# Two wide attentions of a four-layer network on one core: VectorE looks two tiles ahead, and GpSimd subtracts the maximum in the first

## The chip, the core and the metric

The kernel runs on one core of a Trainium2 chip. Its engines work side by side, each through its own program in order, and meet only at semaphores: TensorE (PE; its weight loads are shown apart as PEld), VectorE (DVE), ScalarE (ACT), GpSimd (POOL) and SyncE (SP), which here issues most DMAs. The metric is the device time of one execution in microseconds (us), and lower is better. Small times are in nanoseconds (ns) where marked.

## What is computed

The reference runs four layers over x of 4 x 512 rows of 256 numbers. Each adds a gated cross-attention over 64 context rows per batch, then a gated feed-forward. That makes eight stages, 0 to 7: the even ones are attentions, the odd ones feed-forwards. The change touches stages 0 and 6, the two wide attentions, with 16 heads of 64:

```python
# stage 0
sim  = einsum('bhid,bhjd->bhij', qh, kh) * scale
sim  = where(mask, -finfo.max, sim)
attn = softmax(sim, axis=-1)
out  = einsum('bhij,bhjd->bhid', attn, vh) -> @ Wo + bo
# stage 6
attn = einsum('bhnd,bhsd->bhns', q, k) * scale
attn = clip(attn, -11.0, 11.0)
attn = softmax(attn, axis=-1)
```

Stage 1, behind stage 0, quantises its weights to integers (`round(w / scale)`, clipped); this is the other work that the change moves.

## The kernel before

x stays on the chip as 16 tiles of 128 rows, in four blocks of four tiles; block b is batch b. `NT` is 16, `TB` is 4, `NB` is 4. For both wide attentions, `fold16` (or its spread form for stage 6) has folded the query weights into the keys and the output weights into the values. So one tile needs only these steps:

1. scores on TensorE (`scores`, L661): the transposed normalised tile times the keys, 128 x 1024 into one of two PSUM buffers `sh`. 1024 is 16 heads by 64 keys;
2. VectorE `shift(i)`: in stage 0 mask (L1628, PSUM to `prob[i % 2]` in SBUF), a maximum per head (L1631) and its subtraction (L1633), with a drain between them; in stage 6 a clamp alone (L1636);
3. ScalarE `exps(i)`: the exponential in place (L1245);
4. VectorE `normalise(i)`: sum per head (L1641), reciprocal (L1643), product in place (L1645);
5. TensorE transposes the probabilities in two halves into `pt` (L631), ScalarE copies each half to `probT` (L1182), and TensorE multiplies with the values into `ob` (L661);
6. VectorE adds the result to x (`add`, L1552).

There are two buffers `prob`, one `probT`, two `pt`, two `sh` and two `ob`. Each engine's order is written out by hand.

TensorE in tile i takes the transposes of i, the scores of i+2, the product of i. In the third tile of a block (j == 2) it first transposes the normalised x of the next block (`norm_T`, shown as pt<-ident,xn), which waits for `ln_done` from VectorE's `norm_next` (L1511); ScalarE copies that to `xnT` (L1194 in stage 0, L1191 in stage 6). In stage 0 the last block has no such step; in stage 6 it has one for stage 7.

VectorE in the step of tile i takes: `shift(i+1)`, `add(i-1)`, after the last tile of a block the statistics of x (`norm_stats`, L1496 to L1505) and, in stage 0, its extremes (L1618), then `normalise(i+1)`, and at j == 1 `norm_next`. In the last block of stage 6 that waits for `raw_split`, which GpSimd counts up as it splits weights of stage 7 (L603, L551), one split behind the rstd of each block.

ScalarE in the step of tile i takes: `exps(i+1)`, the two copies of tile i, and at j == 1 the copies of `norm_T`.

GpSimd, while stage 0 runs, turns 14 pieces of the weights of stage 1 into integers (`to_int`, L510, L512, L514; twelve pieces of 256 columns, two of 704) and takes the power -0.5 that gives `rstd` of each block (`block_rstd`, L491). Eight pieces come ahead of the first of these `block_rstd`, then two after each. TensorE waits for all 14 pieces (`q_int`) behind the attention.

Of the kernel before, what the change touches and what calls it, by code (L numbers as in the profile page):

```python
# [24 lines left out]
ALU = mybir.AluOpType  # L25
# [72 lines left out]
def layers_kernel(nc, I, out):  # L98
    ctx = ExitStack()
    with ctx:  # L100
# [3 lines left out]
        def sem(name):  # L104
            return ctx.enter_context(nc.semaphore(name))
# [196 lines left out]
        ln_var, ln_rstd, ln_done = sem("ln_var"), sem("ln_rstd"), sem("ln_done")  # L302
        c_var, c_rstd, c_done = sem("c_var"), sem("c_rstd"), sem("c_done")
        shifted = [sem(f"shifted{s}") for s in range(8)]

        exped = [sem(f"exped{s}") for s in range(8)]
        prob_ready = [sem(f"prob_ready{s}") for s in range(8)]
# [162 lines left out]
        def _(pool):  # L470
# [27 lines left out]
            def block_rstd(t, b):  # L498

                pool.wait_ge(ln_var, t + 1)  # L500
                rsqrt(slice(b * TB, (b + 1) * TB), ln_rstd)
# [11 lines left out]
                pool.drain()  # L513
                pool.tensor_scalar(o, a, MAGIC, None, ALU.subtract).then_inc(q_int, 1)  # L514

            after = {0: range(0, 8), 1: range(8, 10), 2: range(10, 12), 3: range(12, 14)}
            for b in range(NB):
                for c in after[b]:
                    if c < 2 * NFQ:
                        r = RFQ if c % NFQ == NFQ - 1 else P  # L520
                        to_int(qnat[0:r, c * D:(c + 1) * D], qint[0:r, c * D:(c + 1) * D],
                               qw[0:r, 1 + 2 * (c // NFQ), c % NFQ:c % NFQ + 1])
                    else:
                        k, o = c - 2 * NFQ, 2 * NFQ * D + (c - 2 * NFQ) * FQ
                        to_int(qnat[:, o:o + FQ], qint[:, o:o + FQ], qd[:, 1, k:k + 1])
                block_rstd(NB + b, b)

            def largest(k):
                pool.wait_ge(q_amax, k + 1)
# [644 lines left out]
        def _(act):  # L1174
# [63 lines left out]
            def attend16(stage):  # L1238
                def exps(i):
                    if stage == 0:  # L1240
                        act.wait_ge(shifted[stage], i + 1)
                    else:

                        act.wait_ge(sh_taken, Block(i // TB).fill("sh", stage, i % TB)[0] + 1)
                    act.activation(prob[i % 2], prob[i % 2], ACT.Exp).then_inc(exped[stage], 1)  # L1245
                exps(0)
                for b in straight:
                    for j in range(TB):
                        i = b.u * TB + j
                        if i + 1 < NT:  # L1250
                            exps(i + 1)
                        next_norm = stage == 6 or b.u + 1 < NB
                        k0 = 2 * j if j < 2 or not next_norm else 2 * j + 2
                        for half in range(2):
                            n, slot = b.fill("pt", stage, k0 + half)
                            move(n, slot, probT[:, half * 512:(half + 1) * 512])
                        if j == 1 and next_norm:
                            norm_move(stage, b, 4, stage if b.u + 1 < NB else 7)

# [229 lines left out]
        def _(dve):  # L1489
# [130 lines left out]
            def attend16(stage):  # L1620
                def shift(i):

                    b, j = Block(i // TB), i % TB
                    n, slot = b.fill("sh", stage, j)
                    dve.wait_ge(sh_full, n + 1)
                    p = prob[i % 2]
                    if stage == 0:
                        dve.scalar_tensor_tensor(heads(p), mask[:, i, :].unsqueeze(1).broadcast_to([P, H, C]), -FMAX,  # L1628
                                                 heads(sh[slot][:, :]), ALU.mult, ALU.add).then_inc(sh_taken, 1)
                        dve.drain()  # L1630
                        dve.tensor_reduce(mx[:, i % 2, :], heads(p), AX.X, ALU.max)  # L1631
                        dve.drain()
                        dve.tensor_tensor(heads(p), heads(p), over_keys(mx[:, i % 2, :]), ALU.subtract).then_inc(shifted[stage], 1)  # L1633
                    else:

                        dve.tensor_scalar(p, sh[slot][:, :], -11.0, 11.0, ALU.max, ALU.min).then_inc(sh_taken, 1)  # L1636
# [8 lines left out]
                    dve.tensor_tensor(heads(p), heads(p), over_keys(rsm[:, i % 2, :]), ALU.mult).then_inc(prob_ready[stage], 1)  # L1645

                shift(0)
                normalise(0)
                for b in straight:
                    for j in range(TB):  # L1650
                        i = b.u * TB + j
                        if i + 1 < NT:
                            shift(i + 1)
                        if i >= 1:
                            pb, pj = Block((i - 1) // TB), (i - 1) % TB
                            add(pb, stage, pj, [pj])
                            if pj == TB - 1:
                                norm_stats(pb)
                                if stage == 0:
                                    extremes(pb)  # L1660
                        if i + 1 < NT:
                            normalise(i + 1)
                        if j == 1 and (stage == 6 or b.u + 1 < NB):
                            if stage == 6 and b.u + 1 == NB:
                                dve.wait_ge(raw_split, 4)
                            norm_next(stage, b, xn_free(stage, b, 5))
# [559 lines left out]
```

## Time and profile before

| | |
|---|---|
| median of 3 runs | 1029.76 us (1016.65 to 1032.1) |
| profiled execution | 1019.69 us, its span 1018.0 us |
| mean granted TensorE clock of it | 0.888 |
| TensorE, weight loads | 818.9 us busy (80%), 614.9 (60%) |
| VectorE | 647.2 (64%) |
| ScalarE, GpSimd | 342.6 (34%), 311.4 (31%) |
| chain that ended last | PE 53%, DVE 22%, ACT 8%, issue 6% |

Stage 0's attention lies from about 63 to 219 us of the span, stage 6's from about 692 to 829. A row of a timeline gives start, duration, engine, line, operation, output<-input and the count of instructions that it merges; in brackets is the idle time of the engine before it and what ended it. A duration includes latency, so the start of the next row can lie before the end of the one above. Names that stand for slices of a larger buffer are printed as that buffer: `work` holds `prob` and `probT`, `area` holds keys, values and weights.

### The profile page before, as it was taken

The page shows a single profiled execution, that of the slowest core. Times are in us where ns is not written, and L with a number is a line of the kernel's source. Part 1 is how long each engine was busy: PE and PEld are TensorE (multiplying, and loading weights), DVE is VectorE, ACT ScalarE, POOL GpSimd, SP SyncE. Part 2 cuts the span into 40 slices and gives each one's busy share as a digit, 9 for nine tenths or more (in the row PEclk, how much of TensorE's full clock was granted, in tenths as well). Part 3 has the DMA queues.
Part 4 walks back from the last instruction along what each step waited for, and adds up shares of the span by engine and source line. Part 5 has one row for each costly group of instructions (what it writes and reads, how often), then busy time and mean ns, then how long its engine had stood idle before and what let it go on. Part 6 is the DMA issues. An engine that isn't in the chain of part 4 may idle for free.

```text
span 1018.0 us, 13618 instructions
## 1 busy us (share of the span) xinstructions
PE 818.9 (80%) x4214; PEld 614.9 (60%) x4216; DVE 647.2 (64%) x1734; ACT 342.6 (34%) x635; POOL 311.4 (31%) x309
## 2 busy tenths in 40 slices
PE   7679898845777678769993889997999988569992
PEld 6546565532244565559983766764666665459981
DVE  3678888863978566645647644546566745567646
ACT  2322222125832373124550442332222222125540
POOL 1056202611911164724552100212022204614550
PEclk9999999986878898679996876989999998689996
DMA  8449910000000000236526000005000001234427
GB/s 270 106 142 379 320 62 1 0 1 1 0 1 0 32 1 32 100 105 202 178 88 212 1 1 0 1 1 166 1 32 0 1 1 53 83 94 135 143 79 248
DMA packets 55475, 83.31 MB, mean 82 GB/s; under 512 B 14688, under 2 KB 44384, under 8 KB 55136
## 3 DMA queue, kind: packets, MB, share of 16 engines
q1 hardware_dynamic: 48496, 63.52, 20.0%
q0 software_dynamic: 6912, 18.95, 5.2%
q8 instruction: 36, 0.59, 0.2%
q14 instruction: 31, 0.25, 0.1%
HBM read 61.41 MB, written 37.95 MB: 98 GB/s over the span
## 4 chain that ended last, share of the span: by engine, by line
PE 53%; DVE 22%; ACT 8%; issue 6%; DVEq 5%; POOL 3%; DMA 3%; SPq 0%; POOLq 0%; ACTq 0%
PE sh L661 15%; PE ob L661 12%; PE sh L986 6%; PE ob L986 5%; PE pt L631 4%; PE pt L661 2%; DVE work L1633 2%; DVE mx L1631 2%; DVE sm L1641 2%; PE sh L788 2%; DVEq L1630 2%; DVE stats L1498 2%; DVE work L1645 2%; PE pt L978 2%; ACT work L1245 2%
## 5 line engine op out<-in xcount | busy, mean ns | idle before, releaser
L661 PE MATMUL sh<-area,xnT 128*128 128x512 f32 (+1 forms) x384 | 136.2, 504 | 6.8 <-issue 4.1
L491 POOL TENSOR_TENSOR rstd<-var,minush 128x4 f32<-128x4 f32 (+1 forms) x29 | 30.5, 1053 | 362.6 <-DVE var L1505 362.6
L661 PE MATMUL ob<-area,work 128*128 128x256 f32 x512 | 116.3, 380 | 10.4 <-ACT work L1182 10.4
L661 PEld LDWEIGHTS ob<-area,work 128*128 128x128 f32 x512 | 96.6, 190 | 37.4 <-issue 25.4
L566 POOL DMA_INDIRECT yt<-xn,work x80 | 76.7, 959 | 110.7 <-ACT xn L1393 96.8
L661 PEld LDWEIGHTS sh<-area,xnT 128*128 128x128 f32 x384 | 64.3, 201 | 57.4 <-issue 54.1
L1245 ACT ACTIVATE work<-work 128x1024 f32<-128x1024 f32 x32 | 33.8, 1057 | 150.3 <-DVE work L1633 93.7
L559 POOL DMA_INDIRECT xg<-area,dest x64 | 62.1, 971 | 55.2 <-DVE dest L1877 37.8
L631 PE MATMUL pt<-ident,work 128*128 128x128 f32 (+1 forms) x292 | 41.4, 283 | 22.0 <-DVE work L1645 10.9
L661 PE MATMUL ob<-area 128*128 128x256 f32 (+1 forms) x152 | 45.4, 459 | 9.9 <-issue 4.5
L1641 DVE TENSOR_REDUCE sm<-work 128x16 f32<-128x1024 f32 x32 | 38.9, 1217 | 22.5 <-ACT work L1245 22.5
L631 PEld LDWEIGHTS pt<-ident,work 128*128 128x128 f32 (+1 forms) x292 | 33.6, 141 | 30.9 <-DVE work L1645 13.8
L661 PE MATMUL sh<-xnT,area 128*128 128x512 f32 x96 | 49.8, 674 | 0.0
L631 PE MATMUL pt<-ident,xn 128*128 128x128 f32 x164 | 25.6, 307 | 27.9 <-DVE xn L1511 27.9
L1182 ACT COPY work<-pt 128x512 f32<-128x512 f32 (+1 forms) x76 | 40.9, 585 | 19.7 <-PE pt L631 19.3
L1498 DVE BATCH_NORM_STATS2 stats<-x 128x6 f32<-128x256 f32 x128 | 45.0, 414 | 3.0
L661 PEld LDWEIGHTS ob<-area 128*128 128x128 f32 (+1 forms) x152 | 32.6, 220 | 23.6 <-issue 9.1
L1645 DVE TENSOR_TENSOR work<-work,rsm 128x1024 f32<-128x1024 f32 x32 | 41.8, 1307 | 2.4
L631 PE MATMUL pt<-ident,area 128*128 128x128 f32 x168 | 27.2, 309 | 19.2 <-DVE area L1511 10.0
L661 PE MATMUL sh<-area 128*128 (+2 forms) x86 | 27.6, 481 | 16.7 <-DVE work L2115 8.5
L631 PEld LDWEIGHTS pt<-ident,xn 128*128 128x128 f32 x164 | 21.9, 159 | 30.9 <-DVE xn L1511 29.6
L1958 DVE TENSOR_TENSOR xnTR<-pt,xnTR 128x512 fp32r<-128x512 f32 x40 | 27.6, 690 | 18.9 <-ACT xnTR L1373 18.9
(295 smaller groups left out, 1762.1 us busy)
## 6 DMA issues: line engine op xcount, KB each, us to landing
work<-xg SPq DMA_DIRECT2D x80, 129.0 KB, 2.2
area<-in_L_ffn_w SPq DMA_DIRECT2D x4, 2048.0 KB, 12.4
area<-yt SPq DMA_DIRECT2D x8, 1024.0 KB, 8.9
area<-in_L_xattn_Wq SPq DMA_DIRECT2D x2, 1024.0 KB, 9.6
x<-in_x SPq DMA_DIRECT2D x1, 2048.0 KB, 15.0
area<-in_L_xattn_Wo SPq DMA_DIRECT2D x2, 1024.0 KB, 15.9
area<-in_L_xattn_Wkv SPq DMA_DIRECT2D x2, 1024.0 KB, 6.3
out<-x SPq DMA_DIRECT2D x4, 512.0 KB, 2.9
```

The lines of the kernel that those rows point to most:

```text
L491: pool.tensor_tensor(rstd[:, n], var[:, n], minush[:, n], ALU.pow).then_inc(given, 1)
L559: pool.indirect_dma_start(xg_rows[:, :], bass.IndirectOffsetOnAxis(ap=dest[:, b % 2, 2 * j + w:2 * j + w + 1], axis=0), xn_rows(stage, b)[ ...
L566: pool.indirect_dma_start(yt[:, :], bass.IndirectOffsetOnAxis(ap=back_to[:, 2 * i + q:2 * i + q + 1], axis=0), ypair[i % 2][:, q * D:(q + ...
L631: mm = pe.transpose(dst[0:r, c0:c1], src, (idn or ident)[0:src.shape[0], 0:src.shape[0]])
L661: mm = pe.matmul(o, a, b, start=(k == 0), stop=(k == len(lhs) - 1))
L986: mm = pe.matmul(o, lhs[:, a, k * P:(k + 1) * P], w[:, b, bass.ds(off + k * D, D)], start=(k == 0 and t == 0), stop=(k == 1 and t == 2))
L1182: act.copy(dst, src[0:r, 0:cols_]).then_inc(pt_moved, 1)
L1245: act.activation(prob[i % 2], prob[i % 2], ACT.Exp).then_inc(exped[stage], 1)
L1498: dve.bn_stats(stats[:, j, :], tile(j) if tile else xt(b, j))
L1641: dve.tensor_reduce(sm[:, i % 2, :], heads(p), AX.X, ALU.add)
L1645: dve.tensor_tensor(heads(p), heads(p), over_keys(rsm[:, i % 2, :]), ALU.mult).then_inc(prob_ready[stage], 1)
L1958: dve.tensor_tensor(xnTR[:, 0, 1, (i % 2) * 512:(i % 2 + 1) * 512], pt[i % 2][:, :], xnTR[:, 0, 0, (i % 2) * 512:(i % 2 + 1) * 512].bitcas ...
```

## The change

On VectorE, tile 1 is masked before tile 0 is normalised, and each step then normalises tile i+1 first and shifts tile i+2 after it. Statistics, extremes and `norm_next` come behind that. In stage 0 the subtraction of the maximum goes from VectorE to GpSimd (`less_max`), behind a new semaphore `max_known`; two drains go with it. On GpSimd the weight pieces are spread, one after each of the first 14 subtractions, and the `block_rstd` of stage 0's results come at tiles 6, 10, 14 and at the end. ScalarE takes the two copies of tile i before the exponential of tile i+1, in both stages.

```diff
 # GpSimd
-            after = {0: range(0, 8), 1: range(8, 10), 2: range(10, 12), 3: range(12, 14)}
-            for b in range(NB):
-                for c in after[b]:
-                    ...
-                block_rstd(NB + b, b)
+            def weight_to_int(c):
+                ...
+            def less_max(i):
+
+                p = prob[i % 2].rearrange("p (h c) -> p h c", h=H)
+                pool.wait_ge(max_known, i + 1)
+                pool.tensor_tensor(p, p, mx[:, i % 2, :].unsqueeze(2).broadcast_to([P, H, C]), ALU.subtract).then_inc(shifted[0], 1)
+
+            for i in range(NT):
+                less_max(i)
+                if i < 2 * NFQ + KD:
+                    weight_to_int(i)
+                if i >= 6 and i % TB == 2:
+                    block_rstd(NB + (i - 6) // TB, (i - 6) // TB)
+            block_rstd(2 * NB - 1, NB - 1)
 # ScalarE, attend16
-                        if i + 1 < NT:
-                            exps(i + 1)
                         next_norm = stage == 6 or b.u + 1 < NB
                         ...
                             move(n, slot, probT[:, half * 512:(half + 1) * 512])
+                        if i + 1 < NT:
+                            exps(i + 1)
                         if j == 1 and next_norm:
 # VectorE, attend16
-                        dve.tensor_reduce(mx[:, i % 2, :], heads(p), AX.X, ALU.max)
-                        dve.drain()
-                        dve.tensor_tensor(heads(p), heads(p), over_keys(mx[:, i % 2, :]), ALU.subtract).then_inc(shifted[stage], 1)
+                        dve.tensor_reduce(mx[:, i % 2, :], heads(p), AX.X, ALU.max).then_inc(max_known, 1)
                     ...
                 shift(0)
+                shift(1)
                 normalise(0)
                 for b in straight:
                     for j in range(TB):
                         i = b.u * TB + j
-                        if i + 1 < NT:
-                            shift(i + 1)
                         if i >= 1:
                             pb, pj = Block((i - 1) // TB), (i - 1) % TB
                             add(pb, stage, pj, [pj])
-                            if pj == TB - 1:
-                                norm_stats(pb)
-                                if stage == 0:
-                                    extremes(pb)
                         if i + 1 < NT:
                             normalise(i + 1)
+                        if i + 2 < NT:
+                            shift(i + 2)
+                        if i >= 1 and pj == TB - 1:
+                            norm_stats(pb)
+                            if stage == 0:
+                                extremes(pb)
                         if j == 1 and (stage == 6 or b.u + 1 < NB):
```

## Rows read from the trace of the kernel before

**Rows 1.** Windows, a block of stage 0, one of stage 6: busy by engine, clock, DMA.

```profile
119.10:155.20 36.10, 32.58 (x136) 22.23 (x136) 32.25 (x46) 9.14 (x14) 7.57 (x8) 1.00 0.36 120
768.00:800.80 32.80, 32.28 (x138) 22.38 (x137) 20.66 (x34) 9.75 (x14) 5.15 (x3) 1.00 0.00 0
```

**Rows 2.** Timeline of VectorE, one plain tile of stage 0.

```profile
133.10 1.22 DVE L1641 TENSOR_REDUCE sm<-work 128x16 f32<-128x1024 f32 x1 [0.79 <-ACT work L1245]
...
134.72 1.22 DVE L1645 TENSOR_TENSOR work<-work,rsm 128x1024 f32<-128x1024 f32 x1
135.86 1.22 DVE L1628 SCALAR_TENSOR_TENSOR work<-mask,sh 128x1024 f32<-128x1024 uint8 x1
137.17 1.22 DVE L1631 TENSOR_REDUCE mx<-work 128x16 f32<-128x1024 f32 x1
138.46 1.23 DVE L1633 TENSOR_TENSOR work<-work,mx 128x1024 f32<-128x1024 f32 x1
```

**Rows 3.** Timeline of ScalarE, the exponential behind it.

```profile
139.72 1.06 ACT L1245 ACTIVATE work<-work 128x1024 f32<-128x1024 f32 x1 [5.70 <-DVE work L1633]
```

**Rows 4.** Timeline of VectorE, two masks with a normalisation of x between them.

```profile
119.03 1.21 DVE L1628 SCALAR_TENSOR_TENSOR work<-mask,sh 128x1024 f32<-128x1024 uint8 x1
...
128.15 1.22 DVE L1628 SCALAR_TENSOR_TENSOR work<-mask,sh 128x1024 f32<-128x1024 uint8 x1
```

**Rows 5.** Timelines of TensorE and ScalarE, transposes of the next block's x in stage 0.

```profile
125.17 3.69 PE L661 MATMUL ob<-area,work 128*128 128x256 f32 x16 [1.48 <-ACT work L1182]
128.70 1.04 PE L631 MATMUL pt<-ident,xn 128*128 128x128 f32 x8
130.06 1.07 PE L631 MATMUL pt<-ident,work 128*128 128x128 f32 x8 [0.33 <-ACT xnT L1194]
130.97 3.60 PE L661 MATMUL sh<-area,xnT 128*128 128x512 f32 x8
...
129.33 1.08 ACT L1194 COPY xnT<-pt 128x512 f32<-128x512 f32 x2 [4.31 <-PE pt L631]
```

**Rows 6.** Groups by line and shape on GpSimd: count, busy us, mean ns, idle before.

```profile
L510 POOL TENSOR_SCALAR area<-area,qw 128x256 f32<-128x256 f32 x10 | 12.0, 1204 | 1.0
L551 POOL TENSOR_TENSOR wB<-area,wB 128x1024 fp32r<-128x1024 f32 x4 | 11.8, 2953 | 0.6
...
L512 POOL TENSOR_SCALAR area<-area 128x704 f32<-128x704 f32 x2 | 6.0, 2988 | 0.3 <-issue 0.3
...
L603 POOL CAST wB<-area 128x1024 fp32r<-128x1024 f32 x4 | 4.1, 1036 | 8.5 <-DMA area<-in_L_ffn_w 8.5
```

**Rows 7.** Timelines of GpSimd and VectorE, L1645 begun under GpSimd work, twice.

```profile
704.84 2.36 POOL L551 TENSOR_TENSOR wB<-area,wB 128x1024 fp32r<-128x1024 f32 x1
706.11 2.16 DVE L1645 TENSOR_TENSOR work<-work,rsm 128x1024 f32<-128x1024 f32 x1
...
197.14 2.64 POOL L510 TENSOR_SCALAR area<-area,qd 128x704 f32<-128x704 f32 x1
197.95 1.22 DVE L1645 TENSOR_TENSOR work<-work,rsm 128x1024 f32<-128x1024 f32 x1
```

**Rows 8.** TensorE behind an idle stretch at stage 0's start; two windows (clock third from last).

```profile
74.80 1.97 PE L631 MATMUL pt<-ident,work 128*128 128x128 f32 x8 [4.47 <-DVE work L1645]
76.56 5.62 PE L661 MATMUL sh<-area,xnT 128*128 128x512 f32 x8
...
74.80:80.50 5.70, 5.70 (x13) 3.45 (x14) 4.41 (x4) 1.98 (x3) 5.15 (x5) 0.50 1.10 348
...
691.70:695.00 3.30, 3.30 (x4) 1.43 (x5) 0.00 (x0) 0.00 (x0) 2.40 (x6) 0.50 1.07 369
```

**Rows 9.** Timelines of TensorE and VectorE, the end of stage 0.

```profile
205.11 3.69 PE L661 MATMUL ob<-area,work 128*128 128x256 f32 x16 [3.15 <-ACT work L1182]
...
205.66 1.22 DVE L1645 TENSOR_TENSOR work<-work,rsm 128x1024 f32<-128x1024 f32 x1
```

**Rows 10.** Timeline of TensorE, the first transposes of stage 6.

```profile
702.29 1.09 PE L631 MATMUL pt<-ident,work 128*128 128x128 f32 x8 [1.86 <-DVE work L1645]
```

More of the change, by code:

```diff
@@ L304, in layers_kernel @@
         shifted = [sem(f"shifted{s}") for s in range(8)]
+        max_known = sem("max_known")
         exped = [sem(f"exped{s}") for s in range(8)]
@@ L514, in to_int @@
                 pool.tensor_scalar(o, a, MAGIC, None, ALU.subtract).then_inc(q_int, 1)
-            after = {0: range(0, 8), 1: range(8, 10), 2: range(10, 12), 3: range(12, 14)}
-            for b in range(NB):
-                for c in after[b]:
[L519 to L525, printed above, removed]
-                block_rstd(NB + b, b)
+            def weight_to_int(c):
+                if c < 2 * NFQ:
+                    r = RFQ if c % NFQ == NFQ - 1 else P
+                    to_int(qnat[0:r, c * D:(c + 1) * D], qint[0:r, c * D:(c + 1) * D],
+                           qw[0:r, 1 + 2 * (c // NFQ), c % NFQ:c % NFQ + 1])
+                else:
+                    k, o = c - 2 * NFQ, 2 * NFQ * D + (c - 2 * NFQ) * FQ
+                    to_int(qnat[:, o:o + FQ], qint[:, o:o + FQ], qd[:, 1, k:k + 1])
+            def less_max(i):
[9 more added lines that the diff above has]
+            block_rstd(2 * NB - 1, NB - 1)
             def largest(k):
```

## The prediction

> **What bounds the kernel now.** I read the windows by stage first, then the timelines of the engines inside the two wide attentions (stages 0 and 6), and last the shapes on GpSimd. The windows tell how near TensorE is to its limit [rows 1]. A block of four tiles takes 32.8 us in stage 6, of which TensorE is busy 32.3: that stage is TensorE's. In stage 0 a block takes 36.1 us with TensorE busy 32.6 and VectorE 32.3, so neither is full; a chain through both sets it.
>
> The chain is seen on VectorE's timeline [rows 2]. From one L1641 (start 133.10) to the next everything is serial: sum, reciprocal and L1645 (2.76 us up to the next mask), mask 1.31 with its drain, maximum 1.29, L1633 1.14, the addition L1552 behind it, and the exponential of 1.06 on ScalarE, which had sat idle 5.70 us for L1633 [rows 3]. In all that is 7.71 us per tile. TensorE needs 7.76: transposes 0.87, scores 3.44, product 3.45. So in plain tiles the two are equal. Twice per block VectorE carries more. The normalisation L1511 stretches one tile to 9.12 (mask to mask, [rows 4]); with two plain tiles that leaves 11.6 of the block's 36.1 for the tile with statistics and extremes. Together the two are 5.3 us beyond plain tiles.
>
> **The new chain of stage 0.** Looking two tiles ahead does not break it. VectorE's program becomes add(t-1), normalise(t+1), mask and maximum (t+2), add(t), normalise(t+2). Since normalise(t+2) needs the exponential of t+2, which needs GpSimd's subtraction, which needs the mask just issued, nothing of tile t+3 fits between. The cycle is mask and maximum 2.52, handoff 0.1, subtraction on GpSimd, handoff 0.1, exponential 1.06 and 0.03, normalise 2.76: 6.57 plus the subtraction.
>
> **The subtraction's price.** L1633 on GpSimd is not in the trace. The nearest rows are the four 128x1024 TENSOR_TENSOR of L551, mean 2.95 [rows 6]: one took 2.36 [rows 7], which leaves 3.15 for each of the others. Nothing on VectorE with two SBUF inputs runs while GpSimd subtracts, so I take 2.36 and keep 3.15 as the upper bound. The lower bound is the 128x1024 CAST, 1.04 [rows 6]; an operand broadcast over 64 columns might sit anywhere between. The cycle is 8.93, against 7.71.
>
> **Stage 0, summed** from the first mask to the last L1645.
> - 15 cycles at +1.22: +18.3.
> - Statistics, extremes and L1511 leave the chain: -3 x 5.3 = -15.8. They now run while GpSimd and ScalarE work, 3.6 us. Statistics and extremes are the 3.9 beyond a plain tile and the 0.79 that VectorE otherwise idles before L1641 [rows 2]; with the addition, 0.42, that is 5.1, so 1.5 sticks out in each of three blocks. The third hides in the GpSimd delay below: +3.0.
> - norm_next now stands behind mask and maximum (3). But TensorE, in order, transposes xn before it takes tile 2 of the block. Before, it took xn right behind the product with no wait [rows 5]. Now, counted from normalise(2), xn is ready at 2.52 + 1.30, its transposes start at 3.9, tile 2's at 5.25 (1.36 later, the distance in rows 5), its two copies end 1.7 later, at 7.0 (as the two of L1194 do after theirs [rows 5]). With the new ScalarE order exponential 3 stands behind those copies and ends at 8.0, against 6.1: +1.9 per block, in three blocks.
> - In this wait TensorE idles some 4.9 us. After an idle of 4.47 us the granted clock was 0.50, that is 1.2 GHz, until 80.5; eight transposes took 1.97 instead of 1.04 and the scores 5.62 instead of 3.60 [rows 5, 8]. An idle of 3.15 us at full clock, 2.4 GHz, was followed by a product of 3.69, about the full-speed length [rows 5, 9]. I take +1.3 (of at most 1.9 for two groups of transposes) in blocks 1 and 2; in block 0 TensorE is still behind from the start. Sum of the norm term: 3 x 1.9 + 2.6 = +8.3.
> - Quantisation of the weights, 14 pieces on GpSimd, is queued between the subtractions. Pieces of 256 columns (three passes like L510's 1.20 [rows 6], 3.6) and a subtraction fit in 8.93. The two of 704 columns take about 8.5 (three passes, of which L510 took 2.64 [rows 7] and L512 2.99 [rows 6]); with 2.36 that is 10.9, so the next subtraction is 2.0 late, twice: +4.0.
> - Start: mask 1 is issued ahead of normalise(0), so the first two cycles overlap. Counted from mask 0, the first transposes leave at 8.9 (2.52 + 0.1 + 2.36 + 0.1 + 1.09 + 2.76); at low clock, as before, scores 2 end 7.2 later (from 74.80 to 82.1 [rows 8]), and mask 2 follows at 16.4 instead of two cycles, 17.9: -1.5.
>
> That is +16.3 at the last L1645. Before, the last transposes waited for the product of tile 14 (205.11 to 208.8), 1.7 us past the end of L1645 [rows 9]; that wait is gone: -1.7. The product of tile 14 will leave TensorE idle about 3.5 us before tile 15, between the 3.15 that kept the clock and the 4.47 that didn't: half of 2.6, +1.3. Stage 0: +16.
>
> Weight pieces are done before TensorE wants them (q_int 14), so nothing else moves. block_rstd of blocks 0 to 2 stands behind a subtraction and a piece, yet stage 1 alone needs it. No DMA is moved; SP waits on sh_taken of the fold, which is unchanged.
>
> **Stage 6, summed.** The chain is shorter there, with no maximum and no subtraction, and TensorE bounds it. Here the same reordering can't gain, only lose at the seams. Normalise(0) waits for scores 1 and their clamp (1.2): tile 0's transposes leave at 704.5 instead of 702.29 [rows 10]: +2.2. TensorE then idles 4.1 us instead of 1.86, and by rows 8 the clock falls; transposes and scores take 7.2 instead of 4.5, +2.7, or 1.6 if it recovers after 3.3 us as it did at 695 [rows 8]: +1.8 taken, the chance of no fall counted in. L1511 comes behind a clamp: counted from tile 1's transposes, two copies end at 1.7, exponential 2.8, normalise 5.6, clamp 6.8, L1511 8.2, where TensorE, never idle, asks at its 7.76: +0.45 x 4 = +1.8. The last one waits for GpSimd's fourth split, which comes at about the same time: 0. ScalarE's copies ahead of the last exponential: -0.3. Stage 6: +5.5.
>
> Sum +21.5 us (16 and 5.5) on the span of 1018.0; the profiled run was 1019.69, so 1041.2. That run stood 10.1 below the median of 1029.76, and one trace can't tell why; I carry the distance over, so the median goes to 1051.
>
> **A rule weighed.** The weight pieces overlap L1645, which could add a term. L1645 beginning behind a TENSOR_TENSOR of GpSimd took 2.16 instead of 1.23 and ended 1.07 after it; beginning behind a 704-column TENSOR_SCALAR that lasted 2.64 it took 1.22 [rows 7]. The Trainium skill, SBUF — State Buffer, "Who interferes with whom", says that a VectorE instruction with two SBUF inputs and a GpSimd one that reads SBUF exclude each other, the second waiting for the first. The first pair agrees, the second doesn't. By the rule the sum would be the first rival's; by the second pair it is the +21.5 above, which I keep.
>
> **The rivals.**
> - GpSimd's third pass holds L1645. The pass of a 256-column piece is under way when L1645 is due, 2.75 after the subtraction, with about 0.7 left; 12 tiles give +8: 1059. Against it: the 704-column pair of rows 7. Chance 0.1. This is what the Trainium skill's page on SBUF, named above, would have happen.
> - The subtraction takes 3.15 or more, by its broadcast operand: 15 x 0.79 = +12: 1063. For it: three of four L551. Against: L1645 lay in their way. Chance 0.2.
> - Not slower by 2%: TensorE's clock never falls. The norm term loses 2.6, the tail 1.3, stage 6 1.8: +15.8, 1045.5. It decides if the idle stretches stay near 3.15 us, since that one kept the clock. For it: my 4.9 and 4.1 are worked out, not measured. Chance 0.28.
> - The subtraction runs near the CAST's 1.04: the cycle is 7.61, TensorE's 7.76 takes over, 15 x 1.17 = -17 at most: +4, 1034. It turns into a gain only below about 0.9. Against: it is a one-input copy, and every two-input row of that size took more than twice as long. Chance 0.07.
> - My forecast, +17 to +27: chance 0.35.
>
> **The numbers.** 2%, about what a measurement of this kernel can tell from no change, is 20.6 us. Slower by more: the first two (0.3) and three quarters of my own (0.26): 0.56. Within 2%: 0.43. Faster: 0.01, as the floor of stage 0 (32.8 a block against 36.1) gives back 13 us at most. The range is 1036 to 1072: low, clock kept with a somewhat cheaper subtraction or runs like the lowest; high, the subtraction at 3.15 with half of the pass rival. The likeliest case alone: 1047 to 1057.
>
> **What would show it.** In the profile after: L1245 of stage 0 released by GpSimd about 2.4 us after the maximum; masks 8.9 apart; transposes of xn in stage 0 waiting some 5 us for L1511 with a granted clock under 1 behind them; blocks of about 40 us in stage 0 and 33.3 in stage 6; two late subtractions at tiles 13 and 14. I am wrong if plain tiles of stage 0 are under 8 us apart, if the subtraction is far from 2.4, or if stage 6 gets shorter.

## The result

The changed kernel takes 1052.58 us (median of 4 runs, 1047.47 to 1057.39), against 1030.93 for the kernel before, timed again beside it (4 runs). The two medians are 21.7 us apart; the forecast was 1051, +21.5. Runs of one kernel fall into a faster and a slower group, so every ratio in this text is taken from the fast runs of both kernels alone. That ratio is 1.027, with a 95% interval of 1.0157 to 1.0382: the kernel is slower, by 16 to 39 us. The interval includes 2%, so these runs alone leave open whether it is slower by more. A second series of the same kernel, beside other runs of before, gave 1.0326 (1.0238 to 1.0414), all of it above 2%.

Lines move in the changed kernel: the mask is L1641, the maximum L1644, the subtraction on GpSimd L531, the sum L1652, the product L1656, the normalisation of x L1524, the exponential L1258, the copies L1195, transposes L644, matrix products L674. In the kernels of the experiments they lie a few lines further on, or where they were before.

I measure a stage from its first scores to the end of its last product. Stage 0 took 150.95 us before (63.23 to 214.18) and 167.64 after (64.82 to 232.46): +16.7, forecast +16. Stage 6 took 137.5 and 147.2: +9.7, forecast +5.5. Together the two stages are 26.4 us longer in these two traces. The windows of one block show it against [rows 1]: 40.8 us against 36.1 in stage 0, 34.5 against 32.8 in stage 6, TensorE doing the same instructions in both. Windows of the kernel after: a block of stage 0, one of stage 6, two pieces of the tile with the normalisation of x in block 1 of stage 0, and the stretch behind TensorE's wait in the same tile of block 0. The columns are length, busy time of PE, PEld, DVE, ACT and POOL, granted clock, DMA.

```profile
123.10:163.90 40.80, 33.81 (x137) 23.66 (x136) 29.06 (x42) 9.70 (x14) 21.21 (x17) 0.92 0.25 80
763.20:797.70 34.50, 32.57 (x138) 22.33 (x137) 21.46 (x34) 9.67 (x14) 4.36 (x3) 1.00 0.08 23
133.10:138.60 5.50, 0.00 (x0) 0.00 (x0) 5.41 (x8) 0.00 (x0) 2.75 (x2) 0.71 0.06 22
138.70:142.20 3.50, 3.50 (x16) 3.14 (x17) 0.26 (x1) 1.68 (x3) 2.40 (x3) 0.50 0.00 0
...
97.82:101.35 3.53, 3.53 (x16) 3.17 (x17) 0.28 (x1) 1.70 (x3) 2.42 (x3) 0.52 1.15 371
```

A plain tile of stage 0, on VectorE and GpSimd, answers [rows 2]. Timelines of the kernel after:

```profile
105.89 1.21 DVE L1641 SCALAR_TENSOR_TENSOR work<-mask,sh 128x1024 f32<-128x1024 uint8 x1
107.20 1.22 DVE L1644 TENSOR_REDUCE mx<-work 128x16 f32<-128x1024 f32 x1
...
108.50 1.90 POOL L531 TENSOR_TENSOR work<-work,mx 128x1024 f32<-128x1024 f32 x1 [7.96 <-DVE mx L1644]
...
110.44 1.06 ACT L1258 ACTIVATE work<-work 128x1024 f32<-128x1024 f32 x1 [0.48 <-POOL work L531]
...
111.53 1.22 DVE L1652 TENSOR_REDUCE sm<-work 128x16 f32<-128x1024 f32 x1 [2.66 <-ACT work L1258]
...
113.15 1.37 DVE L1656 TENSOR_TENSOR work<-work,rsm 128x1024 f32<-128x1024 f32 x1
114.44 1.21 DVE L1641 SCALAR_TENSOR_TENSOR work<-mask,sh 128x1024 f32<-128x1024 uint8 x1
```

The chain is as serial as forecast: mask, maximum, subtraction, exponential, sum, product, next mask. The cycle is 8.55 (105.89 to 114.44); the forecast was 8.93, because the subtraction takes 1.90 and not 2.36. VectorE idles 2.66 us per tile, where it idled 0.79 before [rows 2].

The tile that holds the normalisation of the next block's x is where the time went. Timelines of the kernel after, VectorE, GpSimd, TensorE and ScalarE:

```profile
133.15 1.21 DVE L1641 SCALAR_TENSOR_TENSOR work<-mask,sh 128x1024 f32<-128x1024 uint8 x1
...
135.59 3.03 DVE L1524 TENSOR_SCALAR xn<-x,mv,rstd 128x256 f32<-128x256 f32 x4
...
135.75 2.00 POOL L531 TENSOR_TENSOR work<-work,mx 128x1024 f32<-128x1024 f32 x1 [3.66 <-DVE mx L1644]
...
138.68 1.97 PE L644 MATMUL pt<-ident,xn 128*128 128x128 f32 x8 [6.99 <-DVE xn L1524]
140.56 1.86 PE L644 MATMUL pt<-ident,work 128*128 128x128 f32 x8
...
142.94 1.06 ACT L1258 ACTIVATE work<-work 128x1024 f32<-128x1024 f32 x1
...
144.04 1.22 DVE L1652 TENSOR_REDUCE sm<-work 128x16 f32<-128x1024 f32 x1 [5.08 <-ACT work L1258]
...
146.80 1.22 DVE L1641 SCALAR_TENSOR_TENSOR work<-mask,sh 128x1024 f32<-128x1024 uint8 x1
```

Mask to mask it is 13.65 us, against 9.12 [rows 4]. TensorE, which before took this x with no wait [rows 5], now idles 6.99 us; its granted clock is 0.50 behind that (window 138.70:142.20), and both groups of transposes take nearly twice as long. The same tiles of the other two blocks take 13.60 and 13.73. The three are 15.4 us above plain ones; the forecast gave them 8.3.

In block 0 the forecast had left the clock at full. TensorE idled only 3.07 us there, and yet the granted clock behind it was 0.52. Timeline of TensorE of the kernel after:

```profile
97.82 1.97 PE L644 MATMUL pt<-ident,xn 128*128 128x128 f32 x8 [3.07 <-DVE xn L1524]
```

Before, an idle of 3.15 us was followed by full clock (1.00 over the product of [rows 9]). So the length of the last idle stretch alone doesn't tell whether the clock falls, and no run here shows what does.

In stage 6 the first transposes follow the first scores by 12.87 us instead of 10.63 (their row of before is [rows 10]), and the next ones come 10.36 later instead of 7.82. That is the forecast start and its low clock. From block 1 on, the transposes of x wait as well. Timelines of the kernel after, GpSimd, VectorE, TensorE:

```profile
774.42 2.36 POOL L564 TENSOR_TENSOR wB<-area,wB 128x1024 fp32r<-128x1024 f32 x1
...
775.33 2.53 DVE L1656 TENSOR_TENSOR work<-work,rsm 128x1024 f32<-128x1024 f32 x1
...
778.91 1.36 DVE L1524 TENSOR_SCALAR xn<-x,mv,rstd 128x256 f32<-128x256 f32 x4
...
780.34 1.09 PE L644 MATMUL pt<-ident,xn 128*128 128x128 f32 x8 [1.40 <-DVE xn L1524]
```

This is the collision of [rows 7], moved: the weight split of GpSimd now lies on the product of the very tile behind which x is normalised.

### The profile page after: what moved, and what is told of

It is laid out like the page before. It is cut to its first block, busy times and chain, and to the rows that moved or that the text cites. A ratio compares the mean times of both kernels' runs of the same rounds, so it can differ in the third digit from the quotient of the medians.

```text
span 1055.7 us, 13602 instructions
## 1 busy us (share of the span) xinstructions
PE 825.3 (78%) x4214; PEld 619.4 (59%) x4216; DVE 634.3 (60%) x1718; ACT 344.8 (33%) x635; POOL 338.5 (32%) x325
## 3 DMA queue, kind: packets, MB, share of 16 engines
q1 hardware_dynamic: 48496, 63.52, 19.4%
## 4 chain that ended last, share of the span: by engine, by line
PE 46%; DVE 17%; issue 13%; ACT 7%; POOL 6%; POOLq 4%; DVEq 3%; DMA 2%; another core or an unknown queue 1%; SPq 0%; ACTq 0%
PE sh L674 13%; PE ob L674 9%; PE pt L644 5%; PE ob L999 4%; PE sh L999 4%; PE pt L674 3%; POOLq L512 3%; PE sh L801 2%; POOL area L511 1%; POOLq L514 1%; DVE x L1805 1%; PE sh L796 1%; POOL area L555 1%; PE pt L991 1%; DVE stats L1511 1%
## 5 line engine op out<-in xcount | busy, mean ns | idle before, releaser
L674 PE MATMUL sh<-area,xnT 128*128 128x512 f32 (+1 forms) x384 | 137.7, 509 | 6.8 <-issue 4.1
L674 PE MATMUL ob<-area,work 128*128 128x256 f32 x512 | 117.5, 383 | 3.2 <-ACT work L1195 2.5
L674 PEld LDWEIGHTS ob<-area,work 128*128 128x128 f32 x512 | 98.0, 192 | 29.6 <-issue 17.6
L674 PEld LDWEIGHTS sh<-area,xnT 128*128 128x128 f32 x384 | 65.7, 205 | 57.9 <-issue 54.5
L1195 ACT COPY work<-pt 128x512 f32<-128x512 f32 (+1 forms) x76 | 42.1, 588 | 138.8 <-PE pt L644 138.1
L1652 DVE TENSOR_REDUCE sm<-work 128x16 f32<-128x1024 f32 x32 | 39.0, 1218 | 80.1 <-ACT work L1258 80.1
L644 PE MATMUL pt<-ident,work 128*128 128x128 f32 (+1 forms) x292 | 46.1, 304 | 25.5 <-DVE work L1656 14.8
L644 PE MATMUL pt<-ident,xn 128*128 128x128 f32 x164 | 27.7, 323 | 48.4 <-DVE xn L1524 48.3
L644 PEld LDWEIGHTS pt<-ident,work 128*128 128x128 f32 (+1 forms) x292 | 37.0, 153 | 35.6 <-DVE work L1656 18.1
L644 PEld LDWEIGHTS pt<-ident,xn 128*128 128x128 f32 x164 | 22.8, 167 | 52.8 <-DVE xn L1524 52.2
L531 POOL TENSOR_TENSOR work<-work,mx 128x1024 f32<-128x1024 f32 x16 | 31.2, 1952 | 63.8 <-DVE mx L1644 63.8
L674 PE MATMUL ob<-area 128*128 128x256 f32 (+1 forms) x152 | 40.6, 422 | 11.3 <-issue 4.5
L674 PE MATMUL sh<-xnT,area 128*128 128x512 f32 x96 | 48.3, 658 | 0.0
L1511 DVE BATCH_NORM_STATS2 stats<-x 128x6 f32<-128x256 f32 x128 | 45.0, 414 | 3.0
L1258 ACT ACTIVATE work<-work 128x1024 f32<-128x1024 f32 x32 | 34.0, 1062 | 36.2 <-POOL work L531 26.8
L1656 DVE TENSOR_TENSOR work<-work,rsm 128x1024 f32<-128x1024 f32 x32 | 43.6, 1362 | 2.6 <-issue 0.3
L644 PE MATMUL pt<-ident,area 128*128 128x128 f32 x168 | 28.0, 317 | 20.4 <-DVE area L1524 10.4
L674 PEld LDWEIGHTS ob<-area 128*128 128x128 f32 (+1 forms) x152 | 29.5, 199 | 22.7 <-issue 8.4
```

The source lines that it names most:

```text
L531: pool.tensor_tensor(p, p, mx[:, i % 2, :].unsqueeze(2).broadcast_to([P, H, C]), ALU.subtract).then_inc(shifted[0], 1)
L644: mm = pe.transpose(dst[0:r, c0:c1], src, (idn or ident)[0:src.shape[0], 0:src.shape[0]])
L674: mm = pe.matmul(o, a, b, start=(k == 0), stop=(k == len(lhs) - 1))
L1195: act.copy(dst, src[0:r, 0:cols_]).then_inc(pt_moved, 1)
L1511: dve.bn_stats(stats[:, j, :], tile(j) if tile else xt(b, j))
L1652: dve.tensor_reduce(sm[:, i % 2, :], heads(p), AX.X, ALU.add)
```

## The experiments

Each ratio is to runs of before made in the same series. The last three columns are us and come from one trace each, those of before and after from the two above. "Between them" is the time from the end of stage 0 to the start of stage 6.

| kernel | ratio to before (95%) | stage 0 | stage 6 | between them |
|---|---|---|---|---|
| before | 1 | 150.95 | 137.5 | 477.5 |
| after | 1.027 (1.0157 to 1.0382) | 167.6 | 147.2 | 482.2 |
| after_again | 1.0326 (1.0238 to 1.0414) | 167.7 | 146.3 | 462.8 |
| sub_only | 1.0075 (0.9994 to 1.0156) | 160.3 | 137.5 | 470.8 |
| order_only | 1.0208 (1.0105 to 1.0312) | 165.7 | 146.3 | 479.7 |
| norm_first | no ratio; medians 1035.96 and 1025.23 | 157.0 | 142.6 | 481.9 |
| tiny_sub | one run, 1039.53 | 154.1 | 146.3 | 479.4 |
| keep_warm | one run, 1045.97 | 164.0 | 146.3 | 480.0 |
| split_first | one run, 1032.91 | 167.6 | 143.2 | 466.0 |
| ahead3_dve | 0.986 (0.9783 to 0.9938) | 145.2 | 137.5 | 476.3 |
| ahead3_dve_again | 0.9915 (0.9872 to 0.9957) | 143.8 | 137.4 | 476.4 |
| ahead3_pool | 0.9876 (0.9818 to 0.9934) | 153.5 | 138.6 | 473.2 |
| ahead3_pool_again | 1.0042 (0.9991 to 1.0092) | 153.5 | 137.5 | 478.9 |
| ahead3_halves | 0.9988 (0.9936 to 1.004) | 150.3 | 138.7 | 475.6 |

**sub_only: the GpSimd part alone.** VectorE's and ScalarE's loops are those of before.

```diff
-                shift(1)
 ...
+                        if i + 1 < NT:
+                            shift(i + 1)
 ...
+                            if pj == TB - 1:
+                                norm_stats(pb)
+                                if stage == 0:
+                                    extremes(pb)
 ...
-                        if i + 2 < NT:
-                            shift(i + 2)
-                        if i >= 1 and pj == TB - 1:
-                            norm_stats(pb)
-                            if stage == 0:
-                                extremes(pb)
```

> The kernel after with the old order on VectorE and ScalarE: only the subtraction of stage 0 is on GpSimd, with the weight pieces between the subtractions. My theory (most of the cost is the new order, through the transposes of the next block's x; the subtraction on GpSimd lengthens the serial chain a little): plain masks of stage 0 8.5 us apart (2.52 + 0.1 + 1.90 + 0.1 + 1.09 + 2.76), TensorE not waiting for the transposes of x beyond 1 us, stage 0 from first scores to last product 158 to 162 us (before 151.0, after 167.6), stage 6 as before at 137.5; total +7 to +11 us on before. Rival (the subtraction on GpSimd is what costs): stage 0 at 165 or more, total +17 or more.

Stage 0 took 160.3 us, stage 6 137.5, and the ratio is 1.0075, some +8 us, with an interval that includes no change. Plain masks are 8.53 apart, and TensorE transposes x without a wait. The stage times fit the theory, and the interval of the total (up to 1.0156, +16) excludes the rival's +17. With the weight pieces behind it, the subtraction on GpSimd costs 9.4 us in stage 0 by itself.

**order_only: the order alone.** The kernel before with VectorE's new order, cut here to the moves of `shift`; the statistics and ScalarE's exponential move as in the kernel after.

```diff
+                shift(1)
                 normalise(0)
 ...
-                        if i + 1 < NT:
-                            shift(i + 1)
 ...
                             normalise(i + 1)
+                        if i + 2 < NT:
+                            shift(i + 2)
```

> The kernel before with the new order on VectorE and ScalarE in both wide attentions; the subtraction stays on VectorE and the weight pieces stay as they were. My theory: plain masks of stage 0 still 7.7 apart, but the tile that holds the normalisation of x 13 or more (before 9.1), with TensorE idle about 5 us ahead of the transposes of x and a granted clock of 0.50 behind; stage 0 163 to 168 us, stage 6 147 as in the kernel after; total +20 to +27 us. Rival (the order is free, GpSimd costs): stage 0 within 3 us of 151, total under +12.

Stage 0 took 165.7 us, stage 6 146.3, and the total is 2.1% longer. Plain tiles stay at 7.7 to 8.2, the one with the normalisation takes 13.4 to 13.5, with a wait of TensorE of 6.73 us in block 1. Timeline of TensorE of order_only:

```profile
140.04 1.97 PE L631 MATMUL pt<-ident,xn 128*128 128x128 f32 x8 [6.73 <-DVE xn L1511]
141.92 1.94 PE L631 MATMUL pt<-ident,work 128*128 128x128 f32 x8
```

So the order alone gives +14.8 and +8.8 of the +16.7 and +9.7. L1511 keeps its length here, but the subtraction on VectorE stands ahead of it. It is not the two parts added: with the subtraction on GpSimd the statistics and extremes hide behind it (that tile is 11.34 in order_only and 10.06 after), which gives part of the longer cycle back.

**norm_first: x normalised ahead of the shift.** The kernel after, with `norm_next` moved.

```diff
                             normalise(i + 1)
+                        if j == 1 and (stage == 6 or b.u + 1 < NB):
+                            ...
+                            norm_next(stage, b, xn_free(stage, b, 5))
                         if i + 2 < NT:
                             shift(i + 2)
 ...
-                            norm_next(stage, b, xn_free(stage, b, 5))
```

> The kernel after, but the normalisation of the next block's x goes right behind normalise(i+1), ahead of the shift. My theory: the tile that holds it falls from 13.7 to about 9.9 in stage 0, TensorE's wait for x is under 1 us there and the clock stays at full; stage 0 155 to 158 us, stage 6 143 to 145; total +6 to +12 us on before. Rival (the serial chain through GpSimd is the whole of it, the transposes of x only its shadow): stage 0 stays above 164.

Stage 0 took 157.0 us, in the forecast window, and stage 6 142.6, a little under it. The medians are 10.7 apart, but the four runs spread from 1019.59 to 1041.12, too far to price one call by the total. By the stage times, moving it gives back 10.6 us of stage 0's 16.7 and 4.6 of stage 6's 9.7. But my details were off. In blocks 1 and 2 TensorE still waits 3.37 and 2.09 us for x. Behind the first the granted clock was 0.50, behind the second 1.00. Timeline of TensorE of norm_first:

```profile
130.97 1.97 PE L644 MATMUL pt<-ident,xn 128*128 128x128 f32 x8 [3.37 <-DVE xn L1524]
```

The tile with the normalisation takes 11.35 in those two blocks, not 9.9: the statistics that stand right ahead of it make it 1.5 late as well. In exchange the next tile is a plain one (8.54).

**tiny_sub: the subtraction's price and its reach.** The diff is cut to GpSimd's instruction; the other edit scales ScalarE's exponential of stage 0 by 0.01.

```diff
-                pool.tensor_tensor(p, p, mx[:, i % 2, :].unsqueeze(2).broadcast_to([P, H, C]), ALU.subtract).then_inc(shifted[0], 1)
+                pool.tensor_tensor(mx[:, i % 2, :], mx[:, i % 2, :], mx[:, i % 2, :], ALU.subtract).then_inc(shifted[0], 1)
```

> The kernel after, leaving work out: GpSimd subtracts 16 columns from themselves instead of the maximum from 1024 columns, and the exponential of stage 0 is scaled by 0.01 so that it stays finite without it. It asks what the 1.90 us of the subtraction cost, and whether they are what makes the four L1524 of VectorE take 3.04 instead of 1.38 us. Theory (GpSimd's reads hold VectorE's second port): L1524 x4 back to about 1.4 in stage 0, plain tiles at TensorE's 7.76, stage 0 147 to 153 us. Rival (L1524 is slow for another reason, such as being issued behind the maximum): it stays near 3.0.

In all three places L1524 falls from 3.03 to 1.53, and the tile with it from 13.6 to 13.7 us to 11.7 to 11.9. Stage 0 is 154.1, a little above the forecast window. Plain tiles take 7.76 to 8.7, so only some reach TensorE's pace. Timeline of VectorE of tiny_sub:

```profile
132.53 1.53 DVE L1524 TENSOR_SCALAR xn<-x,mv,rstd 128x256 f32<-128x256 f32 x4
```

The subtraction lengthens the chain, and it holds VectorE's normalisation of x. The second I had not counted: I had looked only at VectorE's instructions with two inputs in SBUF.

**keep_warm: the low clock's price.**

```diff
+                            if stage == 0:
+                                n, slot = b.fill("sh", stage, j)
+                                sh_slot(n + 2)
+                                for _ in range(6 if b.u == 0 else 14):
+                                    pe.matmul(sh[slot][:, 0:256], ident[:, :], ctxT[:, 0, :], start=True, stop=True)
                             norm_T(stage, b, 4)
```

> The kernel after with idle-filling matmuls in stage 0: where TensorE waits for the next block's x, it first multiplies the identity with 256 columns of the context into the free scores buffer (6 times in block 0, 14 times, some 6 us, in blocks 1 and 2); the results are overwritten. It takes away the low clock behind the wait and leaves the wait. Theory: in blocks 1 and 2 the transposes of x and of the tile take about 1.04 instead of 1.97 and 1.86, the tile with the normalisation falls from 13.65 to 12.3 to 12.6, and stage 0 from 167.6 to 163 to 165 us. Rival (the clock costs nothing on this chain): the tile stays at 13.5 or more.

Timeline of TensorE of keep_warm:

```profile
129.16 6.21 PE L749 MATMUL sh<-ctxT,ident 128*128 128x256 f32 x28
136.34 1.09 PE L644 MATMUL pt<-ident,xn 128*128 128x128 f32 x8 [0.97 <-DVE xn L1529]
137.77 1.07 PE L644 MATMUL pt<-ident,work 128*128 128x128 f32 x8 [0.33 <-ACT xnT L1212]
```

The tile takes 12.45 in all three blocks, instead of 13.60, 13.65 and 13.73, and stage 0 164.0. The low clock costs 1.2 us in each such tile; the forecast had 1.3 in two of them.

**split_first: who holds x in stage 6.**

```diff
                 rest(wB[:, 1, q], raw1[:, q], wB[:, 0, q], raw_split)
+            for b in range(NB):
                 block_rstd(7 * NB + b, b)
```

> The kernel after, but in stage 6 GpSimd does its four weight splits in a row as soon as the weights are in, ahead of all rstd, instead of one behind the statistics of each block. Theory (the split's two-input pass holds L1656 in the tile ahead of L1524, so that x comes late): no L1656 of 2.5 us from block 1 on, TensorE's wait for x falls from 1.40 to about 0.3 in blocks 1 to 3, and stage 6 from 147.2 to 143.4 to 144.4 us. Rival (x is late because it stands behind the clamp): the waits stay at 1.4 and stage 6 above 146.

Stage 6 took 143.2 us. The waits for x in blocks 1 to 3 go from 1.40 to none, and no product (L1657 here) takes 2.5 us there: 1.23 in the tile of the rows below. The splits now meet block 0, where one product takes 2.02 and TensorE waits 0.89 us for x. Timelines of VectorE and TensorE of split_first:

```profile
758.15 1.23 DVE L1657 TENSOR_TENSOR work<-work,rsm 128x1024 f32<-128x1024 f32 x1
759.30 1.22 DVE L1648 TENSOR_SCALAR work<-sh 128x1024 f32<-128x1024 f32 x1
760.43 1.37 DVE L1525 TENSOR_SCALAR xn<-x,mv,rstd 128x256 f32<-128x256 f32 x4
...
761.86 1.09 PE L645 MATMUL pt<-ident,xn 128*128 128x128 f32 x8
```

**ahead3_dve: a look-ahead that breaks the chain.** The kernel before, changed in stage 0 only. A third buffer for the probabilities lets every engine look one tile further: TensorE issues the scores of tile i+3 behind the transposes of tile i, VectorE masks tile i+3 behind the normalisation of tile i+1, and ScalarE takes the exponential of tile i+2 behind the copies of tile i (A is 3 in stage 0). `norm_next`, its transposes and their copies come one tile earlier, the statistics one tile later. The diff is cut to the buffer and the two orders.

```diff
+        prob3 = prob + [area3[:, 6912:7936]]
 ...
+                    shift(0)
+                    normalise(0)
+                    shift(1)
+                    shift(2)
 ...
+                                normalise(i + 1)
+                            if j == 0 and b.u + 1 < NB:
+                                norm_next(stage, b, xn_free(stage, b, 3))
+                            if i + 3 < NT:
+                                shift(i + 3)
 ...
-                        if i + 1 < NT:
-                            exps(i + 1)
+                        if A == 3 and i + 2 < NT:
+                            exps(i + 2)
```

> The kernel before with a look-ahead that does break the chain, in stage 0 only: a third probability buffer, scores three tiles ahead, VectorE normalises tile i+1 and then shifts tile i+3, ScalarE's exponential two tiles ahead, the next block's x normalised and transposed one tile earlier, statistics one tile later. The subtraction stays on VectorE. Theory (before, the chain through both engines sets stage 0): the exponential is hidden, VectorE's own work sets the pace: 33.3 to 34 us a block, stage 0 141 to 145 us (before 151), stage 6 unchanged; total -5 to -10. Rival (stage 0 of before is already at TensorE's pace): no more than 3 us less.

> The look-ahead of three with the subtraction on VectorE, once more. By its stage times (stage 0 5.8 us shorter, stage 1 reached 2.6 us sooner behind it, stage 6 the same) the total is 6 to 10 us under before, 0.990 to 0.994. If the 0.986 of the first time repeats, something outside the two attentions gains too.

It is faster than both kernels, though by less than 2% of before: 0.986 in the first series, 0.9915 (0.9872 to 0.9957) over 12 runs in the second. Stage 0 took 145.2 and 143.8 us. After the first tile VectorE no longer waits for the exponential; a plain tile where VectorE is the bound takes 6.83. Over 110 us of stage 0 VectorE is busy 101, TensorE 105. Window of ahead3_dve:

```profile
80.00:190.00 110.00, 104.94 (x437) 72.45 (x435) 101.20 (x130) 31.80 (x47) 30.82 (x28) 0.98 0.50 171
```

Stage 0 is 5.8 and 7.1 us shorter than before and stage 6 as long; the second series, some 9 us by its ratio with an interval of 4 to 13, agrees with that. The first says 14, with an interval that reaches down to 6. How much of the gain is the third buffer, and how much the earlier `norm_next` and the later statistics, was not tried apart.

**ahead3_pool and ahead3_halves: the same with the subtraction on GpSimd.** In ahead3_halves the two weight pieces of 704 columns are cut into four of 352, one behind each of the last four subtractions.

> The same look-ahead with the subtraction on GpSimd and the weight pieces between the subtractions. Theory: with the chain broken the 1.90 us of the subtraction are hidden, VectorE has 5.7 us per plain tile, and TensorE's 7.76 sets the pace but for delays where a subtraction holds L1645 of VectorE (up to 1.9, absorbed by the look-ahead): 32.8 to 33.8 us a block, stage 0 139 to 144 us; total -6 to -12 on before. Rival (the port conflict and the 704-column pieces cost more than the look-ahead hides): stage 0 above 146.

> The look-ahead of three with the subtraction on GpSimd, once more. Its one trace has stage 0 at 153.5 us, 2.5 more than before, and yet its total was 0.9876 of before. If that trace is typical, the total is within 1% of before; if it was an unlucky one (an idle of 4.28 us for a 704-column piece, with low clock behind), stage 0 comes out near 147 to 150 and the total at 0.985 to 0.995.

> The same with the two 704-column weight pieces cut into four of 352 columns, one behind each of the last four subtractions. Theory (the long pieces hold the subtraction of tiles 13 and 14 and with it TensorE for 4.28 us, at low clock behind): no wait of TensorE above 2.5 us there, stage 0 145 to 149 us, total 0.982 to 0.992 of before. Rival (the port conflicts, not the long pieces, make stage 0 long): stage 0 stays above 151.

The first series said 0.9876, while the trace had stage 0 longer than before. The second, of 12 runs, said 1.0042; the two intervals don't meet. The trace repeated: stage 0 153.5 both times. So the trace was typical, and the first ratio did not repeat; why it was low stays open. The forecast of 139 to 144 us for stage 0 failed, and the rival (above 146) came true. Cutting the pieces took 3.2 us off stage 0 (150.3, between the forecast and its rival); the total is 0.9988 of before. My reason for it was only half right: TensorE still waits 5.15 us near the end. GpSimd's rows say why. Timelines of ahead3_halves, GpSimd, then TensorE:

```profile
199.25 1.04 POOL L496 TENSOR_TENSOR rstd<-var,minush 128x4 f32<-128x4 f32 x1 [3.79 <-DVE var L1529]
200.26 1.90 POOL L535 TENSOR_TENSOR work<-work,mx 128x1024 f32<-128x1024 f32 x1
```

```profile
204.36 6.10 PE L677 MATMUL ob<-area,work 128*128 128x256 f32 x16 [5.15 <-ACT work L1200]
```

An rstd that nobody needs yet waits for late statistics ahead of the last subtraction; ScalarE's exponential waits for that subtraction, its copies behind the exponential, and TensorE's product for the copies. I did not try it with the rstd moved. As run, the subtraction on GpSimd gains nothing measurable even with the chain broken.

**after_again: what repeats.**

> The kernel after, once more, to see what of its trace repeats. If the stage times are set by the chain they repeat within 1 us (stage 0 167.6, stage 6 147.2) and the scatter of the total lies in the stages between and behind; the total is +20 to +30 us on before. If the stage times themselves scatter by several us, no single trace of the other kernels can be read to a microsecond.

The stages repeat: 167.7 and 146.3 against 167.6 and 147.2, and the tiles of stage 0 to 0.07 us. The 0.9 of stage 6 is the low clock at its start, which covered less of it in after_again (the first transposes took 1.28 there, against 1.97). What lies between stage 0 and stage 6, the same instructions in both, took 482.2 and 462.8 us. Most of that difference is one stretch, the last ahead of stage 6. Windows of the kernel after and of after_again, from the same instruction to the start of stage 6, columns as above:

```profile
579.80:714.60 134.80, 120.83 (x576) 91.97 (x576) 68.71 (x296) 47.52 (x112) 17.10 (x25) 0.81 0.01 3
```

```profile
576.30:695.30 119.00, 104.04 (x577) 81.21 (x577) 68.54 (x296) 47.19 (x112) 17.18 (x25) 0.96 0.01 4
```

It is 15.8 of the 19.4 us. The other engines are busy as long in both, and TensorE has a mean granted clock of 0.81 in one and 0.96 in the other; in the trace of before it was 0.82 there. So a difference of two single totals says little here (the two profiled executions of before and after are 37.7 us apart, the two stages 26.4), and the stage times say much.

## Why the prediction was right, and where not

The kernel got slower for the forecast reason: a serial chain and an x that comes late to an in-order TensorE. That the median came within 2 us of the forecast is in part luck: the traces have the two stages 26.4 us longer, not 21.5. The terms of stage 0, counted in the trace from the first mask to the end of the last L1656, are these; before it was 139.9 us, after 158.3, so +18.3, forecast +16.3.

| term | forecast | measured |
|---|---|---|
| 15 longer cycles | +18.3 (8.93) | +12.5 (8.54) |
| statistics, extremes, L1511 leave the chain | -15.8 | -15.8, from rows of before (3 x 5.3) |
| statistics sticking out, two blocks | +3.0 | +3.0 (10.06 a tile) |
| norm tiles | +8.3 | +15.4 (13.60, 13.65, 13.73) |
| 704-column pieces, with the statistics of that block | +4.0 | +5.0 (8.40, 10.40 and 11.86) |
| start | -1.5 | -1.9 |

- **The subtraction** was mis-sized: 2.36 taken, 1.90 measured. That is 5.8 us over the 15 cycles. The bounds held. Against L551's 2.36 it has a broadcast operand and float32 output; which of the two makes it cheaper wasn't tried.
- **The norm term** was mis-sized by nearly as much the other way, so the two cancel. The step that failed is "Nothing on VectorE with two SBUF inputs runs while GpSimd subtracts". In these tiles that is so, but L1524, with one tensor input, runs then and collides too: 3.03 instead of 1.38, ending 0.87 after the subtraction. tiny_sub shows that it is the subtraction. Of a norm tile's 5.1 us beyond a plain one, 1.2 are the clock (keep_warm) and 1.66 the collision. The remaining 2.2 are worked out, not measured apart: the forecast 1.9, with an exponential that would otherwise be 0.46 earlier. The clock term had a second miss: block 0 was left out of it, as TensorE would still be behind there; it idled 3.07 us and lost its clock too. The Trainium skill, SBUF — State Buffer, "Who interferes with whom", counts `tensor_scalar` among the VectorE operations that can take the port pair shared with GpSimd; the trace agrees (3.03 against 1.38).
- **The clock at stage 0's end**: half of 2.6 was forecast for tile 15. It fell for tile 14 instead (an idle of 3.87, transposes of 1.97, product of 5.13) and cost nothing, since VectorE was the later one. The vanished wait of 1.7 came as forecast. So the 1.3 us of that term did not appear.
- **The start**: the forecast's addends, 8.9 and 7.2, make 16.1, and it wrote 16.4. Mask 2 came 15.2 us after mask 0, since the low clock covered less of the scores (4.43 instead of 5.62).
- **Stage 6**: the start (+2.2) and its last copies (-0.3) were as forecast. The low clock cost 2.5 in this trace, forecast 1.8; in the other six traces with this start of stage 6 (after_again, order_only, norm_first, tiny_sub, keep_warm, split_first) it cost 1.7. The wait for x was 0.26 in block 0 (forecast 0.45), but 1.40 and some 0.2 of lateness in each of blocks 1 to 3. The step that failed is "normalise 5.6": I took the product at 1.23 in every tile, although [rows 7] showed it held by this very instruction of GpSimd, and asked of the splits only whether the last was in time. split_first shows it: without the collision the three waits are gone and stage 6 is 4.0 us shorter.
- **The rule weighed**: with GpSimd's single-input passes the product is not held for their length. At 113.15 in the rows above it starts 0.11 us behind one of 0.86 and takes 1.37; others take 1.23. That rival gave 8 us, and in the kernel after it shows at most 0.14 a tile. (The largest such delay in any run is 0.5: in ahead3_dve a product took 1.76, starting 0.09 us behind a pass of 704 columns that took 2.57.) With a two-input pass it is held to the end (2.53 above), as by the rule of the Trainium skill in the same section. The rule makes no difference between the two kinds of pass, since both read SBUF; these runs do, and they decide.
- **The other rivals**: the clock did fall; the subtraction was neither 3.15 nor near 1.04.
- **Luck**: what was right in stage 0 is more the sum than its parts. Two errors of 6 and 7 us with opposite signs stand behind a forecast that is off by 0.7. In stage 6 nothing cancelled, and it is off by 4.2.

## What to carry to other kernels

In the kernels here, looking further ahead in an in-order program gained only where the next tile's first step no longer stood behind the current tile's last wait. Write out one cycle engine by engine and see whether it closes on the same tile. Whatever is placed behind a new step is late by that step and by what the step waits for, and an in-order consumer passes the delay on to everything it has queued: here the late x (15.4 us in stage 0) cost more than the longer chain (12.5). Put small producers of another engine's next input ahead of the long step, and keep GpSimd's two-input passes off the instructions of VectorE that somebody waits for.

## What the hardware showed beside it

- A subtraction of 128x1024 float32 on GpSimd with an operand broadcast over 64 columns takes 1.90 us, on VectorE 1.23 (with 1.14 to the next instruction).
- While it runs, four TENSOR_SCALAR of 256 columns on VectorE take 3.03 us instead of 1.38, and a copy of eight columns (L1517) took 1.64 instead of 0.17. The statistics kept their time beside it (1.41 for four), and so did TENSOR_REDUCE in ahead3_pool (1.21).
- Which of two colliding instructions waits was not always the one that started second. In ahead3_pool a product began at 84.29, 0.71 us ahead of a subtraction, and took 1.37, the subtraction 2.41. At 174.24 another began 0.70 ahead of one, took 3.68 and ended 1.08 after it, while the subtraction kept its 1.89. No run tells the two apart.
- After idle stretches of 3.87 to 6.99 us in the two attentions of the kernel after TensorE's granted clock was 0.50 to 0.53; 0.50 is 1.2 GHz. Shorter ones went either way: 0.53 behind 2.84 (order_only), 0.52 behind 3.07 (after) and 0.50 behind 3.37 (norm_first), but 1.00 behind 3.15 (before). A stretch filled with unneeded matmuls, leaving 0.97 us idle, kept it at full.
